# Attention heads taken four at a time, with one PV column group per head and the maximum rows moved by DMA

**Trace summary.** One profiled execution on the slowest core, in us unless ns is written; L12 is line 12 of the kernel. 1 busy time (PEld: TensorE's weight loads), 2 busy tenths in 40 slices (PEclk: granted clock), 3 DMA queues, 4 the chain that ended last, 5 costly groups with the idle time before them and its releaser, 6 DMA issues.

```text
span 3613.6 us, 58546 instructions
## 1 busy us (share of the span) xinstructions
PE 3368.9 (93%) x20656; PEld 1443.6 (40%) x20656; DVE 2994.8 (83%) x5910; ACT 2644.2 (73%) x4923; POOL 566.4 (16%) x1426
## 2 busy tenths in 40 slices
PE   7968999999999999999999999999946999999996
PEld 3533444444444434444444444444422344444434
DVE  4247999799999999999999999999965799999974
ACT  2325888788888888888888888888823688888872
POOL 3401111111111111111111111111100111111110
PEclk7567999999999999999999999999975799999997
DMA  0024121122122222122122211111022000000000
GB/s 21 1 44 74 35 38 36 30 41 38 34 41 45 41 41 41 40 37 36 36 36 41 42 32 40 28 27 27 12 61 63 19 14 14 20 14 20 14 1 12
DMA packets 100919, 116.40 MB, mean 32 GB/s; under 512 B 22899, under 2 KB 61811, under 8 KB 100374
## 3 DMA queue, kind: packets, MB, share of 16 engines
q1 hardware_dynamic: 100630, 112.66, 15.9%
HBM read 82.20 MB, written 30.41 MB: 31 GB/s over the span
## 4 chain that ended last, share of the span: by engine, by line
PE 81%; ACT 9%; DVE 6%; issue 2%; DMA 1%; SPq 1%; POOL 0%; DVEq 0%; POOLq 0%; ACTq 0%
PE ps L1223 27%; PE ps L1206 26%; PE ps L1113 9%; ACT big L906 7%; PE ps L1071 4%; PE ps L1083 4%; DVE row_max L1513 2%; PE ps L1103 2%; PE ps L1007 2%; PE ps L995 1%; DVE parts L1561 1%; SPq L447 1%; ACT qst L810 1%; PE ps L1027 1%; ACT parts L821 1%
## 5 line engine op out<-in xcount | busy, mean ns | idle before, releaser
L1513 DVE TENSOR_REDUCE row_max<-ps 128x1 f32<-128x512 f32 x4096 | 2615.1, 682 | 280.2 <-PE ps L1113 241.1
L906 ACT ACTIVATE big<-ps 128x512 f32<-128x512 f32 x4096 | 2211.5, 601 | 514.2 <-PE ps L1223 503.7
L1113 PE MATMUL ps<-kst,qst 51*128 51x512 f32 (+1 forms) x4096 | 1568.5, 465 | 64.2 <-DMA kst<-parts_k 45.1
L1223 PE MATMUL ps<-qst,kst 51*128 51x512 f32 (+1 forms) x4096 | 1516.8, 452 | 52.6 <-ACT big L906 41.9
L1223 PEld LDWEIGHTS ps<-qst,kst 51*128 51x128 f32 (+1 forms) x4096 | 689.8, 187 | 1284.4 <-ACT big L906 1021.7
L1206 PE MATMUL ps<-big,vst 128*32 128x512 f32 x8192 | 1114.4, 616 | 2.2 <-ACT big L906 2.1
L1113 PEld LDWEIGHTS ps<-kst,qst 51*128 51x128 f32 (+1 forms) x4096 | 685.4, 188 | 147.3 <-DVE row_max L1513 74.1
L643 POOL TENSOR_TENSOR max_parts<-neg_max,zeros 128x4 bf16<-128x4 f32 x256 | 52.8, 206 | 2174.6 <-DVE neg_max L1518 2174.6
L699 POOL TENSOR_TENSOR qst<-qst,zeros 3x512 fp32r<-3x512 f32 x256 | 264.5, 1033 | 560.2 <-ACT qst L810 560.2
L1206 PEld LDWEIGHTS ps<-big,vst 128*32 128x32 f32 x8192 | 165.7, 108 | 307.6 <-issue 263.0
L810 ACT ACTIVATE qst<-ps 3x512 fp32r<-3x512 f32 x256 | 150.9, 589 | 85.7 <-PE ps L1103 77.7
(11 more groups left out here) (177 smaller groups left out, 1534.7 us busy)
## 6 DMA issues: line engine op xcount, KB each, us to landing
qst<-parts_q SPq DMA_DIRECT2D x288, 128.0 KB
kst<-parts_k SPq DMA_DIRECT2D x176, 128.0 KB, 4.8
parts_q<-parts SPq DMA_DIRECT2D x28, 512.0 KB, 2.8
parts_k<-parts SPq DMA_DIRECT2D x20, 512.0 KB, 2.8
qst<-parts_q SPq DMA_DIRECT2D x128, 64.0 KB
parts_k<-big SPq DMA_DIRECT2D x8, 512.0 KB, 7.2
qst<-nothing SPq DMA_DIRECT2D x128, 24.0 KB
w_q<-in_We SPq DMA_DIRECT2D x24, 64.0 KB, 1.8
```

Source lines behind the costliest of these rows:

```text
L906: act.activation(probs[:, i % 8, :], ps[:, BANK[i], :], ACT.Exp, scale=float(dims[kind]) ** -0.5).then_inc(S["exp_done"], 1)
L1113: pe.matmul(ps[:, MAXES + BANK[i], :], qst[rows_at, q0:q0 + P], kst[rows_at, k0:k0 + BLK], start=True, stop=True).then_inc(S["tile_ready"], 1)
L1223: pe.matmul(ps[:, BANK[i], :], kst[rows_at, k0:k0 + P], qst[rows_at, q0:q0 + BLK], start=True, stop=True).then_inc(S["st_ready"], 1)
L1513: dve.tensor_reduce(row_max[:, par, at:at + 1], ps[:, MAXES + BANK[i], :], AX.X, ALU.max) \
```

**Starting point.**

| | busy us | share of the span |
|---|---|---|
| TensorE matmul (PE) | 3368.9 | 93% |
| VectorE (DVE) | 2994.8 | 83% |
| ScalarE (ACT) | 2644.2 | 73% |
| GpSimd (POOL) | 566.4 | 16% |

**Reference program.**

```python
# layer 2: six cells, each an 8-head attention (head size 16) over all keys
for c in range(NUM_NOD):
    q = ew[c, 0] * (nodes[in_q] @ We[eq] + be[eq])
    k = ew[c, 1] * (nodes[in_k] @ We[ek] + be[ek])
    v = ew[c, 2] * (nodes[in_v] @ We[ev] + be[ev])
    nodes[c] = act_w[c] * _mha(q, k, v, Wq[c], Wk[c], Wv[c], Wo[c]) + q
# _mha: softmax(qh @ kh / sqrt(dh)) @ vh, then @ wo
# layer 3: one 16-head attention (head size 8) with rotary positions
attn = softmax(q @ k * HEAD_DIM ** -0.5); y = (attn @ v) @ wo_w + wo_b
```

**Change tried.**

- Four heads form a group of 64 tiles. The tiles of a group go by quads: the same keys for four heads. The four column groups of PV hold one head each and accumulate over 16 quads, so no partial sums are left to add.
- The accumulator's copy, the fold, the reciprocal, the scaling, the negated maximum, its split on GpSimd and the rows job come once per group.
- The maximum rows are copied by ScalarE once for four heads and moved into the query operand by eight DMAs (before: one copy of three rows by ScalarE and one by GpSimd for each unit).
- The query operand has 12 slots of 512 columns (before 8).
- Maxima run 80 tiles ahead of the scores. They and the jobs share a ring of four PSUM banks, taken in turn; before, maxima had three and jobs one.
- The values for the cells after the first are projected inside the bodies; the drain after cell 0 is gone.

```diff
+HEADS = 4
+GROUP = 16 * HEADS
+STEPS = GROUP // 2
+LEAD = GROUP + 16
+STACKS = 3
+RING = (3, 4, 5, 7)
...
+        def start_turn(n):
+            if n < len(RING):
+                return
+            before = TURNS[n - len(RING)]
+            if before < 0:
+                wait_read(pe, -1 - before)
+            else:
+                pe.wait_ge(S["tile_done"], before + 1)
...
+        def rows_job(g, job):
+            pe.wait_ge(S["maxparts_ready"], g + 1)
+            bank = start_job(job)
             for t in range(QT):
+                for h in range(HEADS):
+                    last = pe.matmul(bank[STRIP * h:STRIP * h + M_ROWS, t * P:(t + 1) * P],
+                                     max_parts[:, g % 2, QT * h + t, :], ident_b[:, :], start=True, stop=True)
+            last.then_inc(S["job_full"], 1)
...
+        def pv_quad(kind, n):
+            g, quad = divmod(n, 16)
+            pe.wait_ge(S["exp_done"], 4 * n + 4)
+            if quad == 0:
+                need(pe, S["acc_copied"], g)
+            t = tokens_of(quad)
+            for h in range(HEADS):
...
+                last = pe.matmul(acc[STRIP * h:STRIP * h + VW, :], value, probs[:, (4 * n + h) % 8, :],
+                                 start=(quad == 0), stop=(quad == 15), skip_group_check=True)
...
+        def send_max_rows(group):
+            sp.wait_ge(S["job_read_act"], ENDS[rows_jobs(group)][1])
+            for h in range(HEADS):
+                at = slot_at(group, h)
+                for row in (M_ROW, HALF + M_ROW):
+                    load(qst[row:row + M_ROWS, at:at + BLK].bitcast(F32), max_rows[STRIP * h:STRIP * h + M_ROWS, :],
+                         "max_rows_in")
...
+            for i in range(x.groups):
+                g = x.first + i
+                for s in range(STEPS):
+                    n = GROUP * g + 2 * s
+                    ahead = n + LEAD
+                    if s == 0:
+                        pe.wait_ge(S["max_rows_in"], 16 * 2 * HEADS * (g + 1))
...
+                    score_tile(kind, n)
+                    if ahead < end_of(g):
+                        max_tile(ahead)
+                    if s % 2 == 1 and (s > 1 or g not in (0, ROT_GROUP)):
+                        pv_quad(kind, n // 4 - 1)
...
+                    score_tile(kind, n + 1)
+                    if ahead < end_of(g):
+                        max_tile(ahead + 1)
...
         def fold_scale(kind, g, job):
-            dve.tensor_reduce(sums[:, :, 0:d + 1], misc.rearrange("p (t g w) -> p t w g", t=QT, w=VW)[:, :, 0:d + 1, :],
-                              AX.X, ALU.add).then_inc(S["misc_free"], 1)
+            dve.tensor_tensor(o_tok[:, :, first * d:(first + HEADS) * d].rearrange("p t (h d) -> p t h d", d=d),
+                              heads_of_bank(job)[:, :, :, 0:d],
+                              recips.unsqueeze(3).to_broadcast([P, QT, HEADS, d]), ALU.mult) \
+                .then_inc(S["job_read_dve"], 1)
```

More of the change, by code:

```diff
@@ L90, in node_col, with score_of, tokens_of, maximum_of @@
     return slot_of(node) * N + blk * BLK
[L95 to L110, removed]
+def score_of(quad):
+    return quad % 2, quad // 2
+def tokens_of(quad):
+    half, c = score_of(quad)
     return QT * (c // 2) + 2 * half + c % 2
-def maxima_of(s):
-    return (1, 8 + 2 * s) if s < 4 else (2, 2 * s - 8)
+def maximum_of(j):
+    head, r = divmod(j, 16)
+    return head, r % 4, 1 - r // 4 % 2, r // 8
@@ L119 @@
 class Body:
[L126 to L130, removed]
-        self.jobs = {}
[L132 to L192, removed]
+    def __init__(self, kind, node, b, first):
+        self.kind, self.node, self.b, self.first = kind, node, b, first
+        self.groups = (NAS_HEADS if kind == "nas" else ROT_HEADS) // HEADS
+        self.last_of_kind = b == NBLK - 1 and (kind == "rot" or node == NODES - 1)
+        self.jobs = {}
+        for i in range(self.groups):
+            if first + i not in (0, ROT_GROUP):
+                self.jobs[i, 3] = ("fold", node, b)
+            if not (self.last_of_kind and i == self.groups - 1):
+                self.jobs[i, 27] = ("rows", node, b)
+        if kind == "nas":
+            self.nas_jobs()
+        else:
+            self.rot_jobs()
@@ new lines, in nas_jobs @@
+    def nas_jobs(self):
+        c, b = self.node, self.b
+        self.block_before = (c, b - 1) if b else (c - 1, NBLK - 1)
+        self.block_after = (c, b + 1) if b + 1 < NBLK else (c + 1, 0)
+        if self.block_before[0] >= 0:
+            self.jobs[0, 7] = ("turn",) + self.block_before
+            self.jobs[0, 13] = ("out",) + self.block_before
+        if self.block_after[0] < NODES:
+            self.jobs[0, 5] = ("q1",) + self.block_after
+            self.jobs[0, 9] = ("q2",) + self.block_after
+        if c + 1 < NODES:
+            self.jobs[0, 11] = ("k1", c + 1, b)
+            self.jobs[0, 15] = ("k2", c + 1, b)
+        if (c, b) == (1, 0):
+            self.jobs[0, 17] = ("v1", 1, NBLK - 1)
+            self.jobs[0, 21] = ("v2", 1, NBLK - 1)
+        if c == 0 and b or 1 <= c < NODES - 1:
+            self.jobs[1, 9] = ("v1", c + 1, b - (c == 0))
+            self.jobs[1, 15] = ("v2", c + 1, b - (c == 0))
@@ L195, with rot_jobs, __init__ @@
+    def rot_jobs(self):
+        if self.b:
+            self.jobs[0, 7] = ("turn", 0, self.b - 1)
+            self.jobs[0, 13] = ("out", 0, self.b - 1)
+        if self.b + 1 < NBLK:
+            self.jobs[1, 5] = ("q1", 0, self.b + 1)
+            self.jobs[1, 9] = ("q2", 0, self.b + 1)
 class Serial:
-    def __init__(self, kind, node, before, jobs):
-        self.kind, self.node, self.before, self.jobs = kind, node, dict(before), jobs
+    def __init__(self, kind, node, first, jobs):
+        self.kind, self.node, self.first, self.jobs = kind, node, first, jobs
@@ L202 @@
 class Prep:
     def __init__(self, kind, node, before, jobs):
-        self.kind, self.node, self.before, self.jobs = kind, node, dict(before), jobs
-        self.at = {job: before["prep"] + i for i, job in enumerate(jobs)}
-        self.has_keys = ("k2", 0) in self.at
+        self.kind, self.node, self.before, self.jobs = kind, node, before, jobs
+        self.at = {job: before + i for i, job in enumerate(jobs)}
     def numbered(self):
         return [(name, b, n) for (name, b), n in self.at.items()]
+NAS_GROUPS = NODES * NBLK * NAS_HEADS // HEADS
@@ L217, in make_plan, with end_of @@
+ROT_GROUP = NAS_GROUPS
+ALL_GROUPS = ROT_GROUP + NBLK * ROT_HEADS // HEADS
+PRIME_ROWS = GROUP + 7
+def end_of(group):
+    return GROUP * (NAS_GROUPS if group < NAS_GROUPS else ALL_GROUPS)
 def make_plan():
     plan = []
[L220 to L232, removed]
@@ L262, in make_plan @@
[L262 to L270, removed]
+        for b in range(NBLK):
+            plan.append(Body("nas", c, b, (c * NBLK + b) * NAS_HEADS // HEADS))
@@ L271, in make_plan, with count_jobs, job @@
+    plan.append(Serial("nas", NODES - 1, ROT_GROUP, finish))
+    rot = [("q1", 0), ("q2", 0)] + [(name, b) for b in range(NBLK) for name in ("k1", "k2")] + over_blocks("v2")
+    plan += [Prep("rot", 0, len(nas), rot), Serial("rot", 0, ROT_GROUP, [("rows", 0, 0)])]
+    for b in range(NBLK):
+        plan.append(Body("rot", 0, b, ROT_GROUP + b * ROT_HEADS // HEADS))
+    plan.append(Serial("rot", 0, ALL_GROUPS, finish))
     return plan
 PLAN = make_plan()
+def count_jobs():
+    number, ring = {}, []
+    def job(x, at):
+        number[x, at] = len(number)
+        ring.append(-len(number))
+    for x in PLAN:
+        if isinstance(x, Serial):
+            prime = x.jobs[0][0] == "rows"
+            for j in range(LEAD if prime else 0):
+                ring.append(GROUP * x.first + j)
+                if j == PRIME_ROWS:
+                    job(x, 0)
+            if not prime:
+                for i in range(len(x.jobs)):
+                    job(x, i)
+        if isinstance(x, Body):
+            for i in range(x.groups):
+                for s in range(STEPS):
+                    ahead = GROUP * (x.first + i) + 2 * s + LEAD
+                    for k in range(2):
+                        if ahead + k < end_of(x.first):
+                            ring.append(ahead + k)
+                        if k == 0 and (i, s) in x.jobs:
+                            job(x, (i, s))
+    return number, ring
@@ new lines, with count_ends @@
+JOB, TURNS = count_jobs()
+TURN_OF = {what: n for n, what in enumerate(TURNS)}
+def count_ends():
+    ends, read, splits = {}, dict(act=0, dve=0), {}
+    for (x, at), n in JOB.items():
+        name = x.jobs[at][0]
+        engine = "dve" if name in ("fold", "out", "k2", "q2") or name == "q1" else "act"
+        read[engine] += 1
+        ends[n] = (engine, read[engine])
+        if name in ("k2", "q2"):
+            splits[n] = len(splits)
+    return ends, splits
+ENDS, SPLIT = count_ends()
@@ L277, in need, with job_named, rows_jobs @@
+def job_named(*what, kind="nas"):
```

(235 more changed lines are left out.)

614 lines of the change are left out of this document (218 added, 396 removed).

**Predicted.** VectorE was taken to bound attention, TensorE close behind. 3,615 - 185 (work) - 45 (idle) - 12 (drain) + 55 (lead) = about 3,430 us; fewer head-boundary stalls made it 3,415, 8 in 10 between 3,340 and 3,500.

**Outcome.** Run time went up by 9.6%.

The changed kernel takes 3934.0 us (median of four runs, 3926.02 to 3973.01), the kernel before 3604.01 us beside it (3581.09 to 3655.97). The ratio is 1.096, 95% interval 1.083 to 1.109: slower by almost a tenth, where 3,415 us was forecast. The profiled execution has a span of 3924.2 us.

What follows compares the result with a forecast made beforehand.

Steps and rivals of the forecast that it cites:

- about 6 us, just what the 4.5 steps before the next group give: At group boundaries: copy, eight maximum-row DMAs at 0.41 us an issue and about 2 us landing just fit before the next group.
- The worst case: At group starts: maximum rows land 3 us late in 64 groups and held job banks stop maxima, giving about 3,640 us.
- The pace inside a group: In attention's steady stretch: VectorE bounds, a maximum costs 0.64 us of it, and nearly all of its 185 us saving comes off.
- The lead: In each of two phases: 56 more maxima run without a score beside them, about 0.5 us each net, 55 us in all.
- 185 of work: In attention's work per head: VectorE saves 0.7 us a head, 185 us in 256 heads, nearly all coming off the time.
- 45 of idle time: Over the body: fewer jobs and a fourth maxima bank give back part of VectorE's idle time, estimated at 45 us.

**Why the prediction was wrong.**

**The main cause: a late chain of DMAs stops TensorE once per group of four heads, and most of these stops are followed by half clock.** The rows of maxima of the next four heads go by a copy and eight DMAs, and the first score of the group waits for all of them. They came late 61 times, 108.6 us of standing still. Half clock followed 44 of the 58 group starts that had a stop of over 0.6 us at full clock: for 3.4 to 10.2 us in the cells, for up to 130 us in rotary, where a tile then takes about 1.0 us. Sending the rows two steps sooner and waiting for their halves separately, with nothing else changed, took the kernel from 3934.0 to 3624.96 us and half-clock time from 1,232 to 655 us. Holding the kernel before in a like way once per four heads, 85 us in all, took it from about 3,600 to 3,963 us.

The two attention layers, the six cells and rotary, pay differently. Between the first score and the last maximum the late rows cost the cells 123 us, of which 81 are standing still. They cost rotary 162 us with only 21 us of standing still; the rest goes with 413 us more at half clock.

The kernel missed the forecast of 3,415 us by 519 us. Of these, 309 us go when the rows come in time, 132 us more when PV is also moved behind the second score of its step, and 78 us are left.

**The step that failed: "about 6 us, just what the 4.5 steps before the next group give".** The prediction took the way of the rows from the copy to the landing at 0.41 us for each of eight issues and 2 us to land, and found just enough time for it. Landing was right (1.84 us); the eight issues took 5.57 us, about 0.7 each. At one group boundary in the cells, 7.42 us passed from the last product for the rows to the last landing, in place of 6. TensorE's other work lasted for 5.67 us of them, so it stood for 1.8 us. The Trainium skill, "DMA: Bandwidth & Descriptors", section "Anatomy of one DMA", gives about 2 us of fixed cost, mostly completion, for a DMA issued from GpSimd. By that, landing should be close to the forecast: the trace agrees with 1.84 us, for DMAs issued from SyncE.

**The worst case was named, and priced without the clock.** Rows late by 3 us in 64 groups were to give 3,640 us, with the banks of the jobs holding up the maxima besides. The stops were shorter than that, 1.8 us on average, and the time was 3,934 us: the sum took a stop for its own length, and what the clock loses behind it at nothing. With the rows in time the kernel took 309 us less, for stops of 109 us.

**The pace inside a group was also overrated, for a reason that was missed.** The estimate summed what each engine sheds and took VectorE as the bound. In the new order PV stands between two scores such that PV, a score, its Exp and the next score of that bank follow one another: 2.60 us for four tiles, as long as VectorE's 4 x 0.64. With the late rows mended the pace was 0.755 us a tile, hardly better than the 0.762 before. Moving PV behind the second score as well brought it to 0.710 us and the kernel to 3493.0 us. Moving PV alone, with the rows as late as they were, left the kernel at 3872.57 us.

**The lead was mis-sized too.** 55 us were added for running maxima 80 tiles ahead. With rows and PV mended, the stretches with only maxima or only scores take 54 + 74 + 55 + 74 = 257 us, against 80 us before. 112 tiles have moved there from the stretches in which both run, worth 85 us at the pace before (3,070 us for 4,048 tiles), so the net cost is about 92 us. Most of the excess is the stretch with only scores, 74 us for 80 tiles where ScalarE's 0.54 us a tile (2211.5/4096 before) would give 43. With the maxima gone, TensorE's clock falls to half there as well: after some 15 us at 0.62 us a tile, the other 59 us pass at 0.99 us a tile.

**What was right.** The work did fall as summed: the fold's transposes from 21.6 to 6.0 us in 400, VectorE's busy time by 149 us (185 were estimated). With the rows in time and PV behind the second score, the stretches in which maxima and scores both run shrink by 290 us. Of these, 85 are the moved tiles, so about 205 us appear of the 230 that were forecast (185 of work and 45 of idle time). Taking off the 92 us of the lead leaves the 113 us by which that kernel's span is shorter than the one before.

**What to carry to other kernels.**

A wait of a busy TensorE is not priced by its length alone: read the granted clock in the windows behind it, stage by stage, and take the tile's cost at half clock for as long as it stays there. When a chain of copy, several DMAs and a wait replaces copies by engines, count every issue at what the trace shows for that kind of transfer, and leave steps to spare. Waiting only for the part that the next tile reads buys time as well: in the kernel with the rows one step sooner and PV moved, the last issue began 1.42 us before the group's first score, which with 1.84 us to land is an estimated 0.4 us too late for a score that waits for all eight. After changing an order, walk the loop through the shared banks once (here PV, score, Exp, score) and set its length beside the busiest engine's.

**What the runs showed of the hardware that was not expected.**

- In the cells, stops of about 1.7 us (1.7 to 2.8) in a TensorE that was 0.8 to 0.9 busy before were followed by half clock 34 times in 46, for 3.4 to 10.2 us. In rotary it was 10 times in 12, for up to 130 us. Why it recovers later there, the runs do not tell. The matmuls of the scores are as long there (449 against 443 ns in the kernel before) but use 35 rows in place of 51; whether that matters was not tested.
- With TensorE held by GpSimd in the kernel before, half clock followed 15 of 24 stops of about 1.74 us in the cells, and 1 of 23 stops of about 0.7 us.
- The clock also fell with no wait over 0.5 us, when TensorE's busy share went from 0.93 to 0.82 as the maxima ended.
- Eight DMAs of 6 KB from SBUF to SBUF took 0.64 to 0.75 us each to issue on one queue at one group boundary in the cells, where loads of 128 KB from memory took 0.41.
